# One exponential over 256 columns for eight small ones, transposed probabilities placed by transfers, and a norm's shift folded into biases

### What does this kernel compute?

```python
def attn_layer(x, Wqkv, qs, ksc, Wo):
    qkv = x @ Wqkv
    ...
    q = l2norm(q) * qs
    k = l2norm(k) * ksc
    ...
    q = q * cos * scale + rotate_half(q) * sin * scale
    k = k * cos * inv + rotate_half(k) * sin * inv
    out = local_attention(q, k, v)      # softmax(mask(q k^T * 8)) v; window 32, so within a row of 32
    ...
    return out @ Wo

def ffn_layer(x, g, bln, W1, b1, W2, b2):
    mu = x.mean(-1, keepdims=True)
    var = ((x - mu) ** 2).mean(-1, keepdims=True)
    xn = (x - mu) / jnp.sqrt(var + 1e-05) * g + bln
    hg = xn @ W1 + b1
    a, gate = jnp.split(hg, 2, -1)
    return a * jax.nn.gelu(gate, approximate=False) @ W2 + b2
...
for i in range(DEPTH):
    x = attn_layer(shift_tokens(x), ...) + x
    x = ffn_layer(shift_tokens(x), ...) + x
```

### What was edited?

On ScalarE a single exponential over 256 columns takes the place of eight over 32. For it, VectorE multiplies the scores by the queries' factors and adds the negated maximum, two products and a reduction on scores that stay in PSUM, and a sum that goes to `srow`. The probabilities are transposed in one VectorE instruction into one of two buffers (`probt`, `probt_odd`), and four transfers a step carry the 32 x 32 blocks from there to their places in `pbd`; the weighted product, its copy and the parts of the output product run one step later than before. The transfers share their queue with the loads of the next layer's weights, which now stand between them at fixed steps. The norm's shift is multiplied by the first feed-forward matrix once a layer (six products of one column) and added to the biases, so that applying the norm is one operation instead of two. The copy of the shifted half of the rounded tokens goes from ScalarE to VectorE.

```diff
+BIAS_STEP = 8
+LAGS = dict(logs=1, inverse=1, scores=2, front=2, exps=3, sums=3, shares=3, turned=4, weighted=5, gather=5)
+WEIGHTED_AT = 1
+PE_AT = dict(out=((4, 0), (4, 2), (4, 3), (5, 0)), centre=(5, 1), var=(5, 2), gates=((6, 1), (6, 2), (6, 2)), ups=((6, 2), (7, 0), (7, 2)), down=(7, 2))
...
+            def place_blocks(k):
+                sp.wait_ge(S["a_tp"], k + 1)
+                if k >= 2:
+                    sp.wait_ge(S["a_pv"], k - 1)
+                for b in range(RT):
+                    rows = slice(b * SEQ, (b + 1) * SEQ)
+                    sp.dma_start(pbd4[rows, k % 2, :, rows], probts[k % 2][rows, :].rearrange("p (u k) -> p u k", k=SEQ))\
+                        .then_inc(placed[k % 2], 16)
+
+            def next_weights(l, n, done, count):
+                a, b = l2_parts[n]
+                sp.wait_ge(S[done], count)
+                sp.dma_start(l2w[:, a:b], l2_d[l, :, a:b]).then_inc(S["in_" + n], 16)
+
+            for k in range(DEPTH * STEPS):
+                place_blocks(k)
+                l, at = divmod(k + LAGS["weighted"], STEPS)
+                if l < DEPTH - 1:
+                    if at == HP + TH:
+                        next_weights(l + 1, "wv", "a_vp", 2 * NT * (l + 1))
+                    if at == HP + TH + 1:
+                        next_weights(l + 1, "wqk0", "a_pr", 2 * (STEPS * l + STEPS - HP // 2))
+                if 1 <= l < DEPTH:
+                    if at == 1:
+                        next_weights(l, "wqk1", "a_pr", 2 * STEPS * l)
+                    if at == 7:
+                        next_weights(l, "wo", "a_wo", NH * l)
+                    if at == HP + 1:
+                        next_weights(l, "w1", "f_up", NH * FIC * l)
+                        next_weights(l, "w2", "f_dn", NH * l)
...
+                if k == BIAS_STEP:
+                    pe.wait_ge(S["in_w1"], l * 16 + 16)
+                    pe.wait_ge(S["a_lp"], l + 1)
+                    for c in range(2 * FIC):
+                        mm(bank(5)[:, TH * SEQ + c:TH * SEQ + c + 1], w1[:, c * P:(c + 1) * P], lpf[:, 1:2], True, True,
+                           skip_group_check=True)
...
-                pe.wait_ge(S["a_pt"], l * RT * STEPS + RT * (k + 1))
+                pe.wait_ge(placed[k % 2], l * 8 * RT * STEPS + 16 * RT * (k // 2 + 1))
...
-            def qfactor(k, hh):
-                return qfac[:, :].rearrange("p (r t m) -> p r t m", r=2, m=SEQ)[:, k % 2, :, hh * (SEQ // 2)]
-
-            def exponents(l, k, hh):
-                if hh == 0:
-                    act.wait_ge(S["a_sub"], l * STEPS + (k + 1))
-                    if after(l, k, 1):
-                        act.wait_ge(S["a_pn"], l * STEPS + k)
-                for t in range(TH):
-                    n = hh * TH + t
-                    cols = slice(n * SEQ, (n + 1) * SEQ)
-                    m = activate(prob[:, cols], srow[:, cols], ACT.Exp,
-                                 scale=qfactor(k, hh)[:, t:t + 1], bias=qbias[:, n:n + 1])
-                if hh == 1:
-                    m.then_inc(S["a_p"], 1)
+            def exponents(l, k):
+                act.wait_ge(S["a_sub"], l * STEPS + (k + 1))
+                if after(l, k, 1):
+                    act.wait_ge(S["a_pn"], l * STEPS + k)
+                activate(prob[:, :], srow[:, :], ACT.Exp).then_inc(S["a_p"], 1)
...
+                act.wait_ge(S["f_b"], l + 1)
...
-                activate(by_row(high)[DH:P, :, 1:SEQ], by_row(half(v, j))[DH:P, :, 0:SEQ - 1], ACT.Copy)\
-                    .then_inc(S["a_xh"], 1)
...
-                    nc.vector.tensor_copy(by_row(high)[DH:P, :, 1:SEQ], by_row(half(v, j))[DH:P, :, 0:SEQ - 1])\
-                        .then_inc(S["a_xh"], 1)
-                dve.wait_ge(S["a_xh"], l * 2 * NH + 2 * (j + 1))
-                tt(low[0:DH, :], half(v, j)[0:DH, :], high[0:DH, :], ALU.subtract).then_inc(S["a_xs"], 1)
+                nc.vector.tensor_copy(by_row(high)[DH:P, :, 1:SEQ], by_row(half(v, j))[DH:P, :, 0:SEQ - 1])\
+                    .then_inc(S["a_xhs"], 1)
+                dve.wait_ge(S["a_xhs"], l * NH + (j + 1))
                 tt(by_row(low)[DH:P, :, 1:SEQ], by_row(half(v, j))[DH:P, :, 0:SEQ - 1], by_row(high)[DH:P, :, 1:SEQ],
                    ALU.subtract).then_inc(S["a_xs"], 1)
+                dve.wait_ge(S["a_xh"], l * NH + (j + 1))
+                tt(low[0:DH, :], half(v, j)[0:DH, :], high[0:DH, :], ALU.subtract).then_inc(S["a_xs"], 1)
...
             def front(l, k):
                 at = l * STEPS + (k + 1)
                 dve.wait_ge(S["a_r"], at)
                 nc.vector.transpose(qfac[:, :].rearrange("p (r h n) -> p r h n", r=2, h=2)[:, k % 2, :, :],
                                     inv[:, k % 4, :, TH * SEQ:NORM_N]).then_inc(S["a_qf"], 1)
                 dve.wait_ge(S["a_s"], at)
+                if k == BIAS_STEP:
+                    tt(lpf[:, 2:2 + 2 * FIC], lpf[:, 2:2 + 2 * FIC], bank(5)[:, TH * SEQ:TH * SEQ + 2 * FIC], ALU.add)\
+                        .then_inc(S["f_b"], 1)
                 s = ps[:, 4 * HALF:6 * HALF].rearrange("p (h n) -> p h n", h=2)[:, :, 0:TH * SEQ]
-                stt(srow[:, :].rearrange("p (h n) -> p h n", h=2), inv[:, k % 4, :, 0:TH * SEQ], 1.0 / L2_EPS, s,
-                    ALU.min, ALU.mult).then_inc(S["a_sm"], 1)
+                units = s.rearrange("p h (t k) -> p h t k", k=SEQ)
+                stt(s, inv[:, k % 4, :, 0:TH * SEQ], 1.0 / L2_EPS, s, ALU.min, ALU.mult).then_inc(S["a_sm"], 1)
                 dve.wait_ge(S["a_sm"], at)
-                nc.vector.tensor_reduce(least, srow[:, :].rearrange("p (u k) -> p u k", k=SEQ), AX.X, ALU.max,
+                dve.wait_ge(S["a_qf"], at)
+                q = qfac[:, :].rearrange("p (r t m) -> p r m t", r=2, m=SEQ)[:, k % 2, 0:SEQ:SEQ // 2, :]
+                tt(units, units, q.unsqueeze(3).to_broadcast([P, 2, TH, SEQ]), ALU.mult).then_inc(S["a_sc"], 1)
+                dve.wait_ge(S["a_sc"], at)
+                nc.vector.tensor_reduce(smax[:, :].rearrange("p (h t) -> p h t", h=2), units, AX.X, ALU.max,
                                         negate=True).then_inc(S["a_mx"], 1)
                 dve.wait_ge(S["a_mx"], at)
-                dve.wait_ge(S["a_qf"], at)
-                tt(qbias[:, :].rearrange("p (h t) -> p h t", h=2), least.rearrange("p (h t) -> p h t", h=2),
-                   qfac[:, :].rearrange("p (r t m) -> p r m t", r=2, m=SEQ)[:, k % 2, 0:SEQ:SEQ // 2, :], ALU.mult)\
+                tt(srow[:, :].rearrange("p (h t k) -> p h t k", h=2, k=SEQ), units,
+                   smax[:, :].rearrange("p (h t) -> p h t", h=2).unsqueeze(3).to_broadcast([P, 2, TH, SEQ]), ALU.add)\
                     .then_inc(S["a_sub"], 1)
...
             def turned(l, k):
                 dve.wait_ge(S["a_pn"], l * STEPS + (k + 1))
                 if after(l, k, 2):
-                    dve.wait_ge(S["a_pv"], l * STEPS + (k - 1))
-                for b in range(RT):
-                    rows = slice(b * SEQ, (b + 1) * SEQ)
-                    nc.vector.transpose(pbd4[rows, k % 2, :, rows], probn[rows, :].rearrange("p (u k) -> p u k", k=SEQ))\
-                        .then_inc(S["a_pt"], 1)
+                    dve.wait_ge(placed[k % 2], l * 8 * RT * STEPS + 16 * RT * (k // 2))
+                nc.vector.transpose(probts[k % 2][:, :], probn[:, :]).then_inc(S["a_tp"], 1)
...
-                stt(b, b, lpf[:, 0:1], cen, ALU.mult, ALU.mult).then_inc(S["f_n0"], 1)
-                dve.wait_ge(S["f_n0"], at)
-                nc.vector.tensor_scalar(nrm, b, lpf[:, 1:2], None, ALU.add).then_inc(S["f_xn"], 1)
+                stt(nrm, b, lpf[:, 0:1], cen, ALU.mult, ALU.mult).then_inc(S["f_xn"], 1)
...
+                if (k, place) == (HP, 0):
+                    ff_params(l)
...
-                    pool.wait_ge(S["a_pt"], l * RT * STEPS + RT * k)
+                    pool.wait_ge(S["a_tp"], l * STEPS + k)
```

More of the change, by code:

```diff
@@ L45 @@
 SLOTS = 3
-PE_AT = dict(out=((3, 3), (4, 0), (4, 2), (4, 2)), centre=(5, 1), var=(5, 2), gates=((6, 1), (6, 2), (6, 2)), ups=((6, 2), (7, 0), (7, 2)), down=(7, 2))
+BIAS_STEP = 8
+LAGS = dict(logs=1, inverse=1, scores=2, front=2, exps=3, sums=3, shares=3, turned=4, weighted=5, gather=5)
+WEIGHTED_AT = 1
+PE_AT = dict(out=((4, 0), (4, 2), (4, 3), (5, 0)), centre=(5, 1), var=(5, 2), gates=((6, 1), (6, 2), (6, 2)), ups=((6, 2), (7, 0), (7, 2)), down=(7, 2))
 ACT_AT = dict(square=(5, 4), scale=(6, 0), gates=(6, 5), high=(7, 5), v=(12, 5), qk0=(13, 5), qk1=(2, 5))
@@ L139, in program @@
         norm = sb("norm", 4 * 2 * NORM_N)
-        qbias, qfac = sb("qbias", UN), sb("qfac", 2 * TH * SEQ)
+        qfac = sb("qfac", 2 * TH * SEQ)
         srow, prob, probn, probt = (sb(n, UN * SEQ) for n in ("srow", "prob", "probn", "probt"))
         pbd = w0[:, 0:2 * UN * P]
+        probts = probt, sb("probt_odd", UN * SEQ)
         smax, sden, srec = sb("smax", UN), sb("sden", UN), sb("srec", UN)
@@ L217, in program @@
```

(95 more changed lines are left out.)

### What does the profiler show before the change?

How to read it: one execution, slowest core, us unless ns; L and a number is a source line. 1 busy time by engine, 2 the same in 40 slices (tenths; PEclk the granted TensorE clock), 3 DMA queues, 4 the chain that set the end, 5 groups by cost and what they waited for, 6 DMA issues and landing times.

```text
span 1409.7 us, 36265 instructions
## 1 busy us (share of the span) xinstructions
PE 1220.6 (87%) x14280; PEld 807.9 (57%) x14280; DVE 1024.0 (73%) x2166; ACT 872.9 (62%) x1898; POOL 832.1 (59%) x690
## 2 busy tenths in 40 slices
PE   8899899889998778888888888988898879896687
PEld 4577587668886455555455545554555455553365
DVE  3665568777776788887778877887788778884476
ACT  1010088745554778777777776777777777773376
POOL 0344252258887877766666666667666766661043
PEclk9899999989999999999999999999999999996899
DMA  7001000131100001001000110000000100000000
GB/s 327 1 0 45 23 1 1 40 116 50 45 23 1 3 3 47 2 18 47 19 3 17 32 35 3 17 21 32 16 18 19 36 14 17 20 2 1 0 1 15
DMA packets 8301, 39.92 MB, mean 28 GB/s; under 512 B 1176, under 2 KB 2072, under 8 KB 7472
## 3 DMA queue, kind: packets, MB, share of 16 engines
q1 hardware_dynamic: 8112, 37.36, 7.6%
HBM read 36.83 MB, written 0.52 MB: 26 GB/s over the span
## 4 chain that ended last, share of the span: by engine, by line
PE 44%; ACT 19%; issue 13%; DVE 12%; POOL 10%; DMA 0%; ACTq 0%; POOLq 0%; DVEq 0%; SPq 0%
PE ps L318 44%; ACT prob L752 7%; ACT scratch L752 4%; POOL scratch L1419 3%; ACT norm L752 3%; DVE swp_odd L1258 2%; POOL probn L1419 2%; POOL region_h L1419 2%; DVE w L1294 2%; POOL swp_odd L1419 2%; POOL x_res L1419 1%; DVE scratch L1258 1%; ACT region_h L752 1%; ACT L923 1%; DVE scratch L995 1%
## 5 line engine op out<-in xcount | busy, mean ns | idle before, releaser
L752 ACT ACTIVATE prob<-srow,qbias,qfac 128x32 f32<-128x32 f32 x768 | 253.9, 405 | 85.9 <-POOL probn L1419 75.6
L752 ACT ACTIVATE scratch<-ps 128x512 f32<-128x512 f32 x310 | 172.4, 588 | 127.4 <-PE ps L318 106.0
L1294 DVE STREAM_TRANSPOSE w<-probn 32x256 f32<-32x256 f32 x384 | 167.3, 436 | 56.7 <-POOL probn L1419 29.9
L1419 POOL TENSOR_TENSOR scratch<-scratch,trig 128x512 f32<-128x512 f32 x96 | 122.7, 1279 | 135.0 <-DVE scratch L1258 135.0
L1419 POOL TENSOR_TENSOR ghid_low<-region_h,ghid_high 128x512 fp32r<-128x512 f32 x94 | 129.6, 1403 | 117.9 <-ACT ghid_high L752 116.7
L1419 POOL TENSOR_TENSOR swp_odd<-swp_odd,trig 128x512 f32<-128x512 f32 x96 | 122.9, 1280 | 96.4 <-DVE swp_odd L1258 96.4
L318 PE MATMUL ps<-w,region_a 128*64 128x128 f32 x1536 | 112.6, 292 | 54.0 <-DVE w L1294 54.0
L752 ACT ACTIVATE region_h<-ps 128x512 f32<-128x512 f32 x144 | 85.1, 593 | 104.6 <-PE ps L318 102.8
L318 PEld LDWEIGHTS ps<-w,region_a 128*64 128x64 f32 x1536 | 88.5, 144 | 100.7 <-DVE w L1294 55.3
L1419 POOL TENSOR_TENSOR x_res<-x_res,scratch 128x512 f32<-128x512 f32 x48 | 64.8, 1354 | 119.8 <-DVE scratch L998 87.7
L318 PE MATMUL ps<-xs_high,w_high 128*128 128x512 f32 x192 | 91.1, 475 | 27.5 <-ACT norm L752 14.4
(11 more groups left out here) (218 smaller groups left out, 3115.1 us busy)
## 6 DMA issues: line engine op xcount, KB each, us to landing
l2w<-in_l SPq DMA_DIRECT2D x24, 512.0 KB, 4.0
region_a<-in_gw SPq DMA_DIRECT2D x9, 768.0 KB, 4.4
region_b<-in_l SPq DMA_DIRECT2D x1, 4612.0 KB, 25.3
region_a<-in_ew SPq DMA_DIRECT2D x2, 2048.0 KB, 12.7
l2w<-in_l SPq DMA_DIRECT2D x6, 384.0 KB, 3.2
region_b<-in_l SPq DMA_DIRECT2D x1, 2068.0 KB, 7.6
w<-in_w SPq DMA_DIRECT2D x1, 1220.0 KB, 6.2
l2w<-in_l SPq DMA_DIRECT2D x6, 192.0 KB, 2.4
```

What stands on the lines that cost most here:

```text
L752: return nc.scalar.activation(out, in_, func, **kw)
L1294: nc.vector.transpose(pbd4[rows, k % 2, :, rows], probn[rows, :].rearrange("p (u k) -> p u k", k=SEQ))\
L1419: return nc.gpsimd.tensor_tensor(out, a, b, op)
```

### How fast was the old version?

| | before |
|---|---|
| median of 3 runs | 1414.32 us (1409.38 to 1414.76) |
| the profiled execution: its own time, its span | 1411.63 us, 1409.7 us |
| busy share of PE, DVE, ACT, POOL over the span | 87%, 73%, 62%, 59% |
| the chain that ended last, by engine | PE 44%, ACT 19%, issue 13%, DVE 12%, POOL 10% |
| its largest pieces by line | PE ps 44%, ACT prob 7%, ACT scratch 4% |

### Faster or slower?

The edit saved 4.7% of the run time.

| | before | after |
|---|---|---|
| median of 4 runs each | 1414.14 us (1409.38 to 1414.76) | 1347.56 us (1342.59 to 1351.28) |
| ratio to before, 95% interval | | 0.9534 [0.9493, 0.9575] |
| span of the profiled execution | 1409.7 us | 1340.8 us |
| TensorE busy, not busy in that span | 1220.6, 189.1 us | 1217.8, 123.0 us |
| the chain by engine: PE, ACT, DVE, POOL | 44%, 19%, 12%, 10% | 59%, 7%, 19%, 4% |

The changed kernel is 4.7% faster, inside the range and 13 us under the predicted 1,361 us. The span fell by 68.9 us and the time in which TensorE is not busy by 66.1 us (189.1 - 123.0): TensorE does the same work and waits less.

A forecast was written before the change was run, and what follows sets the result against it. TensorE was taken to set the pace. Of its waits 65 us were counted as won (36, 14.4 and 15), less 12 us given back: net 53 us, so 1,361 us, range 1,315 to 1,400.

The forecast's parts named there:

- TensorE sets the pace, and only its idle time can be won: Attention stage: TensorE, busy 87%, sets the pace; its standstill, about 110 us over the stage, is all that can be won.
- A loop through three engines makes the waits: Attention steps: next exponentials wait for GpSimd's shares, those for sums over all eight; the loop makes much of TensorE's standstill.
- One exponential costs less than two of the small ones: ScalarE, each attention step: one exponential of 256 columns replaces eight 331 ns apart, costs under two, saves 2 us.
- 36 us of the weighted product's 54.0 us, the wait for the transposes: TensorE's weighted product: two thirds of its 54.0 us wait for the transposes behind the exponentials, 36 us, counted as won.
- 14.4 us at the projection, for the norm's logarithm: TensorE's waits for the norm's logarithm: 14.4 us counted as won, as ScalarE gets there sooner.
- 15 us for all other waits: TensorE's waits other than those for the transposes and the norm's logarithm: 15 us counted as won.
- 12 us given back at the layer norm's centring, for the later output product: Centring: three VectorE additions, about 2 us, half exposed in each of 12 half layers behind the later output product, cost 12 us.
- The rival that 128-byte pieces cost as much as the packets before: Placing transfers: at 211 ns a piece, a step needs 13.5 us and the kernel about 1,860 us; slower overall given 0.12.

### Why the prediction came out, and which of its steps did not

The main cause, outright: the eight small exponentials a step cost ScalarE about 2.2 us more than the single one (8 x 331 ns against 416 ns), and they stand in ScalarE's queue ahead of the squares of queries and keys and of copies, on which TensorE's next products wait. With the eight exponentials put back alone, the changed kernel went from 1347.6 to 1407.4 us; with the four VectorE transposes put back alone, to 1377.2 us; with both, to 1418.9 us, about the time before. The two parts make the gain, and some 18 us of it only exist when both are there.

- **TensorE sets the pace, and only its idle time can be won.** This held. Its busy time is 1220.6 us before and 1217.8 after, and the time outside it fell by 66.1 us of a span that fell by 68.9.
- **A loop through three engines makes the waits: the next exponentials wait for GpSimd's shares, these for VectorE's sums, these for all eight exponentials.** This step failed as a mechanism, though it pointed to the right instructions. With the eight exponentials and a second buffer that cuts the loop through GpSimd, the kernel took 1404.3 us, 3 us less than without the buffer, and ScalarE's wait moved from the shares (63.9 us) to the biases from VectorE (60.9 us). Seven added exponentials that depend on nothing, in the changed kernel, cost 147.8 us ahead of the squares and 45.1 us behind the inverse norms. So it is ScalarE's time in the order of its queue that is paid, about 0.7 us for each added microsecond early in the step and 0.2 late, and no single wait. By these two prices the eight exponentials, four early and four late, would cost an estimated 87 us a run; put back they cost 59.8, with VectorE busy 54.8 us less, so the prices hold in kind and not to the microsecond. A wait that the profile names as the longest on an engine need not be the one whose removal helps: by the order of the program the ring of squares, turns (the rotation of queries and keys), maximum and exponentials closes at the next slowest place.
- **One exponential costs less than two of the small ones.** Right: 416 ns against 662. The Trainium skill, page "ScalarE: Activation LUTs", section "What ACT_TABLE_LOAD costs", states 186 ns + 0.833 ns per column and about 93 ns for each operand of one value a partition, with back-to-back ones overlapping by about 93 ns. An estimate from these figures is 399 ns for 256 columns and 399 ns for 32 columns with scale and bias, one of the latter every 306 ns; the trace agrees within 5% on the first two, with 416 and 405, and has 331 for the third.
- **36 us of the weighted product's 54.0 us, the wait for the transposes.** Near in size and wrong as a gain. The wait fell by 44.6 us, to 9.4. But it is the extra step of slack that takes it away, not the transfers, and by itself that wins nothing: with eight exponentials and four transposes back and the later product kept, the wait is 8.2 us and the kernel took 1418.9 us. TensorE then waited elsewhere, 28.5 us ahead of the norms' products (10.2 before) and 23.5 ahead of the products for the values (3.1 before). What the transfers won is VectorE's time: with the four transposes alone put back, VectorE is busy 1071.8 us instead of 946.7, the norms' products wait 33.1 us for it instead of 11.4, and the kernel took 29.7 us longer.
- **14.4 us at the projection, for the norm's logarithm.** This term failed: that logarithm is not what the product waits for. Four stops of 3.4 to 3.9 us before are four stops of 3.6 to 3.8 us after, 15.0 us in all, now without a releaser. ScalarE does get there sooner, as forecast, but TensorE then stands still for another 2.3 us behind the logarithm's end (691.79 to 694.10 us), and with seven more exponentials on ScalarE one product begins before the logarithm has ended (902.72 against 902.79 us). The four stops stand where TensorE's loop over layers 1 to 5 returns to its start. Layer 1, which is entered without a return, has no such stop: its first product waits 0.82 us in the changed kernel and begins ahead of the logarithm. So the trace points to the loop's return; no run took the loop away.
- **15 us for all other waits.** Mis-sized. The feed-forward products alone lost 31.5 us of waits (34.1 to 2.6). These come back to 33.0 us with the eight exponentials put back, so it is ScalarE that frees them. Folding the norm's shift does not: without the fold the kernel took 1346.1 us.
- **12 us given back at the layer norm's centring, for the later output product.** Right. The centring product waits 15.4 us instead of 2.1, and 1.5 us when the output product's parts stand where they stood.
- **The rival that 128-byte pieces cost as much as the packets before, which would have made the kernel slower.** It did not come true: the packets of the queue rise by 104,448 and its share of 16 engines from 7.6% of 1409.7 us to 14.5% of 1340.8 us, which makes 13 ns for each added packet (98,304 of them the pieces of 128 bytes), against 211 ns for the packets of 4.6 KB before. By the byte they are not cheap: by an estimate from the same shares the added 12.61 MB moved at about 9 GB/s an engine, against 22 for the packets before. The Trainium skill, page "DMA: Bandwidth & Descriptors", section "Why small descriptors are slow (HBM only)", says that transfers within SBUF do not suffer from small pieces as those from HBM do. The trace bears this out only in part: a packet takes 13 ns, but the rate is less than half of that of the larger packets. The danger was latency, not rate: with the product four steps behind the projection, as before the change, the same transfers made TensorE wait 157 us and the kernel took 1516.9 us.

That the total came near the forecast is partly luck. Of TensorE's waits 65 us were counted and 79 fell away, against which the centring took 13. The 14.4 us for the logarithm did not come (the projection's waits fell by 3.3), the feed-forward products made up for them with 16.5 us more than the 15 counted, and the wait for the transposes fell by 9 us more than counted, though its fall wins nothing by itself.

### What carries over to other kernels?

Where several engines work through in-order queues, price an instruction by what stands behind it in its own queue: here a microsecond of ScalarE cost 0.69 us ahead of the squares and 0.21 us behind them, though ScalarE was busy only half of the run. Small operations that differ only in a scale and a bias can be worth merging even when VectorE must then do the scaling: here it won 41.7 us by itself, and 59.8 where VectorE was relieved of the four transposes at the same time. When work moves from an engine to transfers, give the reader the whole latency, from the issue of the first to the landing of the last, as slack in its order; a step too little cost 169 us here, up to 57 of them as slower products, and a step more only 13 us of waits. A wait at the edge of a loop may be the loop's own, whatever the profile names as its releaser: look at an entry that has no return.

### What did the runs show of the hardware?

A transfer within SBUF of 32 KB in 256 pieces of 128 bytes landed 2.0 us behind its issue (median), and a packet that the transfers added took some 13 ns of an engine. Issuing four of them in a row took 2.55 of the 4.0 us from the transpose's end (703.72) to the product's start (707.74) in the kernel with the earlier product. A VectorE transpose of 128x256 took 435 to 439 ns and one of 32x256 436 ns: three quarters of the partitions were idle in the four small ones. Behind each of the four returns of its loop over the layers TensorE stood still for 3.4 to 3.9 us in the kernel before and 3.6 to 3.8 us in the changed one. With seven more exponentials ahead of the squares TensorE was busy 85% of the span instead of 91%, its mean granted clock was 0.929 against 0.962, and the same products took 1269.1 us instead of 1217.8. The added work is ScalarE's alone, so the slower products are put down to the longer waits; no run takes the two apart.
